# GpSimd's programs of a graph network kernel: loops written out, index columns read from the table itself

## The diff under test

All loops of the GpSimd programs are written out, and each indirect DMA reads its index column in the full table (`idx_src`, `idx_dst`, `idx_node`, `idx_lvl`, `idx_out`). The copies into `ring_idx` and their waits are gone. The rows of the node table land in `info_flat` at once, without the small tile and its copy; GpSimd waits for all of them at the end of the stage. The last scatter no longer waits for the slot's previous scatter before it goes on to the next group. The other engines' programs stay as they are.

```diff
--- before.py
+++ after.py
@@ -103,7 +103,7 @@
     return isinstance(it, int) and it == n - 1
 
 
-def staggered(engine, n, plan, body, tail=1, before=None, drain=True):
+def staggered(engine, n, plan, body, tail=1, before=None, drain=True, rolled=True):
@@ -123,7 +123,7 @@
     head = min(2, n)
     for i in range(1, head):
         tick(i)
-    if n - tail > head + 1:
+    if rolled and n - tail > head + 1:
         with engine.Fori(head, n - tail) as i:
             tick(i)
         head = n - tail
...
@@ -812,24 +809,15 @@
 
             @block.gpsimd
             def _(pool):
-                def ask_rows(ids, g, p, count):
-                    pool.tensor_copy(ring_idx[:, p, :], ids[:, bass.ds(g * G, G)]).then_inc(idx_copied, 1)
-                    pool.wait_ge(idx_copied, count)
-                    pool.sem_inc(ring_free, 1)
+                for g in range(NG):
+                    p = g % 2
+                    wait(pool, rows_out[p], 16 * (g // 2))
                     for k in range(G):
+                        t = g * G + k
                         pool.indirect_dma_start(
                             out=extra[:, 4 + p, k * P:(k + 1) * P], out_offset=None, in_=x,
-                            in_offset=bass.IndirectOffsetOnAxis(ap=ring_idx[:, p, k:k + 1], axis=0),
+                            in_offset=bass.IndirectOffsetOnAxis(ap=idx_src[:, t:t + 1], axis=0),
                         ).then_inc(rows_in[p], 16)
-
-
-                def pair(i):
-                    for p in range(2):
-                        wait(pool, rows_out[p], 16 * i)
-                        ask_rows(idx_src, 2 * i + p, p, 2 * i + (p + 1))
-                pair(0)
-                with pool.Fori(1, NG // 2) as i:
-                    pair(i)
                 for p in range(2):
                     pool.wait_ge(rows_out[p], 8 * NG)
 
@@ -837,49 +825,31 @@
 
                 pool.wait_ge(node_out, 16)
 
-                def ask_info(it, j, tiles):
+                def ask_info(group, tiles):
                     for k in tiles:
+                        t = group * G + k
                         pool.indirect_dma_start(
-                            out=ring_info[:, j, k, :], out_offset=None, in_=node_dram,
-                            in_offset=bass.IndirectOffsetOnAxis(ap=ring_idx[:, j, k:k + 1], axis=0),
-                        ).then_inc(info_in[j], 16)
-
-                def take_ids(group, j):
-                    pool.tensor_copy(ring_idx[:, j, :], idx_node[:, bass.ds(group * G, G)]).then_inc(idx_copied, 1)
-
-                def keep_info(it, j):
-                    pool.wait_ge(info_in[j], 16 * G * it + 16 * G)
-                    pool.sem_inc(ring_free, 1)
-                    pool.tensor_copy(info_flat[:, bass.ds((US * it + j) * G, G), :], ring_info[:, j, :, :]
-                                     ).then_inc(info_copied, 1)
+                            out=info_flat[:, t, :], out_offset=None, in_=node_dram,
+                            in_offset=bass.IndirectOffsetOnAxis(ap=idx_node[:, t:t + 1], axis=0),
+                        ).then_inc(info_in, 16)
 
                 for j in range(US):
-                    take_ids(j, j)
-                for j in range(US):
-                    pool.wait_ge(idx_copied, NG + j + 1)
-                    ask_info(0, j, range(G))
+                    ask_info(j, range(G))
 
                 def dense(stage, it, j):
-                    if stage == "keep":
-                        keep_info(it, j)
-                        take_ids(US * it + (US + j), j)
                     if stage == "ask0":
-                        pool.wait_ge(idx_copied, it * US + (NG + US + j + 1))
-                        pool.wait_ge(info_copied, it * US + (j + 1))
-                        pool.sem_inc(ring_free, 1)
-                        ask_info(it, j, (0, 1))
+                        ask_info(US * it + (US + j), (0, 1))
                     if stage == "ask1":
-                        ask_info(it, j, (2, 3))
+                        ask_info(US * it + (US + j), (2, 3))
                     if stage == "ask2":
-                        ask_info(it, j, (4, 5, 6))
+                        ask_info(US * it + (US + j), (4, 5, 6))
                     dense_chain.pool(pool, stage, it, j, ring_free)
 
                 def source(stage, it, j):
-                    if stage == "join" and first(it):
-                        keep_info(DENSE_IT, j)
                     source_chain.pool(pool, stage, it, j, ring_free)
 
-                dense_then_source(pool, dense, source)
+                dense_then_source(pool, dense, source, rolled=False)
+                pool.wait_ge(info_in, 16 * 2 * NG * G)
...
@@ -1151,17 +1119,14 @@
                     else:
                         b, ids, source, to, arrived = IN[j], idx_lvl, table, rows[IN[j]], gathered
                         wait(pool, summed, n + (1 - IN_BACK[j]))
-                    pool.sem_inc(passed, 1)
-                    pool.tensor_copy(ring_idx[:, b, :], ids[:, bass.ds(n * G, G)]).then_inc(idx_copied, 1)
-                    pool.wait_ge(idx_copied, n + 1)
-                    pool.sem_inc(passed, 1)
                     for k in range(G):
+                        t = n * G + k
                         pool.indirect_dma_start(
                             out=to[:, k * P:(k + 1) * P], out_offset=None, in_=source,
-                            in_offset=bass.IndirectOffsetOnAxis(ap=ring_idx[:, b, k:k + 1], axis=0),
+                            in_offset=bass.IndirectOffsetOnAxis(ap=ids[:, t:t + 1], axis=0),
                         ).then_inc(arrived[b], 16)
 
-            staggered(pool, N_IT, PLAN, body)
+            staggered(pool, N_IT, PLAN, body, rolled=False)
...
@@ -1280,24 +1244,16 @@
 
         @block.gpsimd
         def _(pool):
-            def body(it):
-                for j in range(US):
-                    if not (isinstance(it, int) and it == 0):
-                        pool.wait_ge(pe_s[j], PE_.at(it - 1, "turn_z"))
-                        pool.sem_inc(ring_free, 1)
-                    pool.tensor_copy(ring_idx[:, j, :], idx_lvl[:, bass.ds((US * it + j) * G, G)]
-                                     ).then_inc(idx_copied, 1)
-                    pool.wait_ge(idx_copied, US * it + j + 1)
-                    pool.sem_inc(ring_free, 1)
-                    for k in range(G):
-                        pool.indirect_dma_start(
-                            out=B(j, 1)[:, k * P:(k + 1) * P], out_offset=None, in_=table,
-                            in_offset=bass.IndirectOffsetOnAxis(ap=ring_idx[:, j, k:k + 1], axis=0),
-                        ).then_inc(rows_in[j], 16)
-
-            body(0)
-            with pool.Fori(1, IT) as it:
-                body(it)
+            for g in range(NG):
+                it, j = g // US, g % US
+                if it:
+                    pool.wait_ge(pe_s[j], PE_.at(it - 1, "turn_z"))
+                for k in range(G):
+                    t = g * G + k
+                    pool.indirect_dma_start(
+                        out=B(j, 1)[:, k * P:(k + 1) * P], out_offset=None, in_=table,
+                        in_offset=bass.IndirectOffsetOnAxis(ap=idx_lvl[:, t:t + 1], axis=0),
+                    ).then_inc(rows_in[j], 16)
@@ -1576,25 +1532,15 @@
         if level == 5:
             @block.gpsimd
             def _(pool):
-                def body(it):
-                    for j in range(US):
-                        if not (isinstance(it, int) and it == 0):
-                            pool.wait_ge(stored[j], STORES * it)
-                            pool.sem_inc(rows_final, 1)
-                        pool.tensor_copy(ring_out[:, j, :], idx_out[:, bass.ds((US * it + j) * G, G)]
-                                         ).then_inc(idx_ready, 1)
-                        pool.wait_ge(idx_ready, US * it + j + 1)
-                        pool.wait_ge(dve_s[j], it * DVE_.n + DVE_.n)
-                        pool.sem_inc(rows_final, 1)
-                        for k in range(G):
-                            pool.indirect_dma_start(
-                                out=out, out_offset=bass.IndirectOffsetOnAxis(ap=ring_out[:, j, k:k + 1], axis=0),
-                                in_=B(j, 3)[:, k * P:(k + 1) * P], in_offset=None,
-                                bounds_check=N - 1, oob_is_err=False).then_inc(stored[j], 16)
-
-                body(0)
-                with pool.Fori(1, IT) as it:
-                    body(it)
+                for g in range(NG):
+                    it, j = g // US, g % US
+                    pool.wait_ge(dve_s[j], it * DVE_.n + DVE_.n)
+                    for k in range(G):
+                        t = g * G + k
+                        pool.indirect_dma_start(
+                            out=out, out_offset=bass.IndirectOffsetOnAxis(ap=idx_out[:, t:t + 1], axis=0),
+                            in_=B(j, 3)[:, k * P:(k + 1) * P], in_offset=None,
```

(27 more changed lines are left out.)

## The program it belongs to

```python
def gcn(x):      # two layers, each with its own gamma and beta
    norm = deg_row[row]**-.5 * deg_col[col]**-.5 * edge_weight
    h = x + segment_sum(norm[:, None] * x[row], col)
    return elu(layernorm(h) * gamma + beta)
def relational(x):
    obj = x @ W_obj.T + b_obj
    msg = relu(obj[src] + (edge_attr @ W_rel.T + b_rel) + obj[dst])
    return relu(segment_sum(msg, dst))
def sage(x):     # two layers, a relu between them
    agg = segment_sum(x[src], dst) / max(deg, 1)
    return x @ W_self.T + agg @ W_neigh.T + b
def light(x):
    return segment_sum(x[row] * norm2[:, None], col)
x = layernorm(x + gcn(x))
x = layernorm(x + relational(x))
x = layernorm(x + sage(x))
x = layernorm(x + light(x))
```

## Baseline

| | |
|---|---|
| median of 3 executions | 4692.05 us (4691.77 to 4702.56) |
| profiled execution | 4688.68 us, span 4687.0 us |
| PE, PEld busy | 72%, 64% |
| DVE, ACT busy | 59%, 51% |
| POOL busy | 54%, 2484 instructions |
| instruction queues q8, q14 | 0.2%, 0.0% of the DMA engines' span |

### Profiler output for the unedited kernel

The page is one execution under the profiler, slowest core; times in us unless marked ns, Lnnn a source line. Parts: engine busy times, 40 slices in busy tenths (PEclk is TensorE's granted clock), DMA queues, the critical chain, the costliest instruction groups (busy, mean ns, idle before and its releaser), DMA issues. The chain is left out here.

```text
span 4687.0 us, 69769 instructions
## 1 busy us (share of the span) xinstructions
PE 3373.9 (72%) x24672; PEld 3003.6 (64%) x24672; DVE 2759.6 (59%) x3531; ACT 2406.3 (51%) x3788; POOL 2510.1 (54%) x2484
## 2 busy tenths in 40 slices
PE   6805999997998676677758677667698767777452
PEld 6805888876777565666658577666566657666442
DVE  6904888886887565556648422765524656566421
ACT  0005999996998454566547322255445543365110
POOL 5767777772333377247722575057504760277476
PEclk9957999998999788888889789888898888888765
DMA  2241222224775587755469476854495549754541
GB/s 61 78 117 49 72 72 72 75 75 151 251 251 196 167 256 233 227 176 170 160 195 258 145 230 207 276 187 166 134 268 179 170 146 273 235 169 161 160 136 56
DMA packets 676479, 780.12 MB, mean 166 GB/s; under 512 B 73823, under 2 KB 529201, under 8 KB 676280
## 3 DMA queue, kind: packets, MB, share of 16 engines
q1 hardware_dynamic: 588024, 663.44, 44.1%
q0 software_dynamic: 62720, 101.20, 8.4%
q10 hardware_dynamic: 25536, 12.85, 0.9%
HBM read 467.64 MB, written 312.10 MB: 166 GB/s over the span
## 5 line engine op out<-in xcount | busy, mean ns | idle before, releaser
L1159 POOL DMA_INDIRECT buf<-level,ring_idx x784 | 834.9, 1065 | 302.4 <-issue 213.1
L220 PE MATMUL psum<-center,buf 128*128 128x128 f32 x5880 | 752.5, 286 | 168.7 <-ACT buf L279 126.0
L220 PEld LDWEIGHTS psum<-center,buf 128*128 128x128 f32 x5880 | 723.7, 201 | 216.1 <-ACT buf L279 142.8
L348 DVE TENSOR_REDUCE small<-buf 128x7 f32<-128x896 f32 x560 | 595.2, 1079 | 410.8 <-ACT buf L284 386.9
L211 PE MATMUL psum<-ident,buf 128*128 128x128 f32 x4312 | 620.4, 291 | 223.3 <-DVE buf L342 94.5
L211 PEld LDWEIGHTS psum<-ident,buf 128*128 128x128 f32 x4312 | 521.0, 150 | 284.4 <-DVE buf L342 130.6
L312 ACT ACTIVATE buf<-psum,cols 128x896 f32<-128x896 f32 x560 | 594.2, 1098 | 125.2 <-PE psum L211 117.3
L342 DVE TENSOR_TENSOR buf<-psum,small 128x896 f32<-128x896 f32 x448 | 478.8, 1083 | 61.9 <-ACT small L304 59.7
L284 ACT ACTIVATE buf<-psum 128x896 f32<-128x896 f32 x420 | 383.5, 920 | 215.1 <-PE psum L220 205.1
L842 POOL DMA_INDIRECT ring_info<-node,ring_idx x392 | 401.1, 1023 | 113.0 <-issue 105.9
L279 ACT COPY buf<-psum 128x896 f32<-128x896 f32 x140 | 126.5, 904 | 453.2 <-DMA extra<-in_x_dram,ring_idx 314.5
(11 more groups left out here) (186 smaller groups left out, 6535.4 us busy)
## 6 DMA issues: line engine op xcount, KB each, us to landing
level<-buf SPq DMA_DIRECT2D x280, 448.0 KB, 3.3
extra<-sums SPq DMA_DIRECT2D x168, 448.0 KB, 4.2
buf<-level SPq DMA_DIRECT2D x168, 448.0 KB, 5.0
sums<-extra SPq DMA_DIRECT2D x140, 448.0 KB, 4.4
buf<-in_x_dram SPq DMA_DIRECT2D x112, 448.0 KB, 3.3
out_dram<-buf SPq DMA_DIRECT2D x112, 448.0 KB, 2.5
buf<-match SPq DMA_DIRECT2D x108, 448.0 KB, 5.5
extra<-match SPq DMA_DIRECT2D x60, 448.0 KB, 5.6
```

The lines of the kernel that those rows point to most:

```text
L220: mm = pe.matmul(ps(j)[:, at], B(j, k)[:, at], m, start=not bias, stop=not bias or last_of_bank(t))
L348: step(dve.tensor_reduce(small[:, j, 4 if last else 0, :], wide(B(j, 5 if last and not source else 2)), AX_X, ALU.add))
L1159: pool.indirect_dma_start(out=to[:, k * P:(k + 1) * P], out_offset=None, in_=source, in_offset=bass.IndirectOffsetOnAxis(ap=ring_idx[:, b, ...
```

## On the chip

Run time went down by 4.0%.

The changed kernel takes 4503.65 us (4501.55 to 4505.61, 4 executions) against 4694.99 us (4691.77 to 4702.56): 0.9598 of the time before, 95% interval 0.9586 to 0.961, or 191 us less.

What follows compares the result with a forecast made beforehand. GpSimd's list of indirect DMAs was taken to bound the kernel wherever it gathers or scatters. Savings of 30 (first gather), 26 (relational), 28 (scatter) and 120 us (five levels) sum to 204 us, giving 4488 us, between 4445 and 4550.

Steps and rivals of the forecast that it cites:

- GpSimd's pace bounds the gathers: Wherever the kernel gathers or scatters, GpSimd's list of indirect DMAs was said to bound it; GpSimd hardly waits for others.
- the long stage from 358 to 1545 us: Stage said to be bound by TensorE and ScalarE, so that what GpSimd saves there should not show.
- 24 us for each of the five levels beside node groups: Five gathers beside node groups: 24 us saved each, 120 us together, other engines with 100 us idle taking up part.
- 26 for the relational one: Relational gather: 26 us saved, from some 28 us of copies and the 22.8 us wait behind them.
- 28 for the scatter: Scatter: 28 us saved, from some 30 us of copies and the 24.8 us wait behind them.
- the price of a boundary: Copy and wait per group in the four gathers by level: 119 us over 112 groups, 1.06 us each.
- 30 us for the first gather: First gather: 30 us saved, from some 29 us of copies and the 22.9 us wait for them.
- 204 us forecast: Whole kernel: total saving expected from the first gather, relational gather, scatter and five levels beside node groups.
- copy and wait are what costs: Per group, one copy of seven columns and the wait behind it go, all together 235 us of GpSimd's time.
- written out code costs and brings nothing: GpSimd's written out loops: code must be fetched, but no cost expected, since issue gaps match those of looped gathers.

## Afterwards

### Why the prediction was right in time and place, and where its steps missed

**The main cause.** The 191 us came off GpSimd's list of indirect DMAs, which sets the pace of all eight passes: the seven gathers and the scatter. At the boundary between two groups of seven DMAs stood a copy (0.20 us with VectorE idle) and a gap (0.81 us); an ordinary issue gap (0.30 us) took their place, 0.71 us less for each of 28 groups in a pass. Most of that, 0.54 us, was neither the copy nor the loop, but the increment of an unused semaphore between the wait for the copy and the next DMA: with it the trace has the wait in a record of GpSimd's sequencer (POOLq), 0.02 us long, and the next DMA starts 0.76 us after it. With all copies and waits in place and only that increment removed from a kernel with its loops written out, the gap fell to 0.27 us and the time from 4686.33 to 4559.49 us. Some 24 of these 127 us are shorter DMAs in the first gather (196 times 1.132 against 1.011 us); the rest, 103, fits 0.54 us for 28 groups in each of seven passes, 106. The remaining 56 us down to 4503.65 are copies and waits. In the profiled executions the six gathers behind the first gave 45 us of it; there a copy takes 0.28 us on average beside the other engines and its gap 0.27, against the 0.30 us, which makes 42. The scatter gave 20.5 us (0.71 for each of 28 groups). The first gather gave nothing: it took 267.1 us with copies and without the increment, and 271.2 in the changed kernel, whose DMAs there are longer again.

**That GpSimd's pace bounds the gathers: right.** With the copies out of the five gathers beside node groups alone, 99 us of the 191 appeared; with the first gather alone changed, 37 us. In the last gather beside node groups of the changed kernel VectorE's waits for gathered rows fell from 73.8 to 53.4 us, and the stage from 343.9 to 323.1.

**That the long stage from 358 to 1545 us would show nothing: right.** It took 1191.1 us before and 1191.3 after, though GpSimd's copies in it are gone too.

**24 us for each of the five levels beside node groups, 26 for the relational one, 28 for the scatter: too much in sum.** They measured 19.2, 21.7, 27.5, 15.6 and 20.8 us, 104.8 for the 120, then 18.8 and 23.5. The step that failed is the price of a boundary: it took 1.06 us as saved in full and left the issue between the DMAs as it was, at 0.27 us for each. That 0.27 is the sum of the issue gaps divided by all seven DMAs of a group, but only six of them had such a gap, of 0.30 us. Without the copy the seventh gets one too: in the four gathers by level 20.4 us of the 118.7 us of copies and waits came back so, and GpSimd waited 7 us longer for TensorE (18.9 us, from 11.7). In the relational level GpSimd needed 22.9 us less for its pass, and the work behind it began only 17.1 us sooner (VectorE's `extra<-psum`, 299.0 and 281.9 us after the pass began). In the scatter a boundary cost 0.21 + 0.90 us and costs 0.30, which for 28 groups is the 23 us measured; so the wait for the slot's previous scatter, which the change also dropped, is not needed to explain it.

**30 us for the first gather: too little, it was 40.7.** Its copies were worth 20, as in the other passes. The other 20 came from shorter DMAs, 196 times 1.157 against 1.056 us, which no step had. While VectorE runs its short comparisons (busy 156.5 of 160 us from 40 to 200 us in the kernel before), a DMA of GpSimd took one of a few lengths in the nine kernels with float16 numbers, 1.40, 1.08 or 1.01 us, against 0.94 us with VectorE idle. That the two misses partly cancel, 204 us forecast against 191, is luck.

**That copy and wait are what costs: incomplete.** The profile names the copy as what ended the idle time, and the sum follows it. The increment in that gap is in no row of the timeline or the groups. Put back with its wait, but without the increment, the copy cost only 0.17 us a group in the first gather with VectorE idle.

The trace does have a record of it under POOLq, on the increment's line, and its operands name both the semaphore waited for and the one increased. In the kernel before, at a boundary of the first gather, and in all of that gather:

```profile
L818 POOLq EVENT_SEMAPHORE  x1: 17/17/17, 320.7 to 320.7; - x1
...
L818 POOLq EVENT_SEMAPHORE  x28: 17/17/17, 45.7 to 349.1; - x28
```

The copy there ends at 320.69 us, the record starts 0.03 us later and lasts 0.02 us, and the next DMA starts at 321.50, 0.76 us after the record's end. So it is for all 28 groups of the first gather, all 140 of the five gathers beside node groups and the 28 of the relational one (0.76 us in the median, 1.08 at most). With the increment gone the record is gone too: in all 196 groups of these seven gathers the wait is among the operands of the first DMA, which starts 0.27 us after the copy in the median. With the increment put back into the changed kernel, without copies, the record lies well ahead of its group's first DMA, 4.7 us in the median in the first gather and 12.2 us in the others, and the gap is the ordinary 0.30 us; in 16 of 168 groups the DMA starts 0.75 to 0.91 us after it. In the scatter, where the increment was removed as well, the wait for the copy stands with a MOVE of the sequencer before the DMA, and the gap is 0.80 us.

So the increment's own 0.02 us is not what costs. What goes with the long gap in the gathers is where the wait stands: in a record of the sequencer ahead of the DMA, 0.76 us, or with the DMA itself, 0.27 us behind the copy. Nothing here shows why, and it is not so everywhere: beside the node groups of the kernel before, where such records lie between the copy and the DMA too, 13 of 14 DMAs for rows of the node table started 0.15 or 0.16 us after the copy, and one 0.81.

**That written out code costs and brings nothing: right.** Loops alone written out gave 0.9993 of the time before (0.9981 to 1.0005). The prediction says that such code must be fetched: of the two instruction queues q8 stayed at 123 packets, and q14 went from 76 to 86 there and to 79 in the changed kernel.

**What stays open.** Which length the DMAs of the first gather settle in. A copy for each group gave 1.40 us in five kernels (in three of them 1.02 us from about 180 or 190 us on), but 1.01 in the one with copies read by the DMAs and no increment; without copies it was 1.08 in two and 1.02 in one. The whole gather took between 264 and 312 us over these kernels. Neither copies, nor waits, nor the place of the index columns sorts them; the phase of the two engines against each other is an argument that wasn't tried. A stage can also differ by more than the effects told here without a known cause: the one of level 4, with the same instructions in it, took 480.4 us in the changed kernel and 467.4 in the one with the idle copies in its first gather. So the saving of a single level is known less well than the sum.

### What to carry to other kernels

Where an engine's list of short instructions sets the time, price the boundary between groups by the gap before and the gap that will stand there afterwards, since the ordinary issue gap comes back (0.30 us here). Look at what stands in the source between a wait and the next instruction: an increment that nobody waits for, in no row of the timeline, cost some 100 us here, more than the copies beside it. Look for the sequencer's records by source line, and see which record has the wait: in the gathers here the DMA came 0.76 us after it where it was the sequencer's, and 0.27 us after the copy where it was the DMA's own. Where the profile names one instruction as the releaser, put back its neighbours one at a time before it is blamed.

### What the runs showed of the hardware

- In the seven gathers the gap between the copy waited for and the next DMA was 0.81 us in the median with a semaphore increment directly behind the wait, and 0.27 us without it. With it the wait stands in a record of the sequencer, and the DMA starts 0.76 us after that. With the increment, but no copy, the record lies 4.7 us (first gather) and 12.2 us (the five others) ahead of the DMA in the median, and the kernel took 4507.63 against 4503.65 us, intervals of the ratios overlapping.
- Beside the node groups of the kernel before 13 of 14 DMAs started 0.15 or 0.16 us after a copy, with such a wait and increment between them.
- In the scatter the wait for the copy stands with a MOVE of the sequencer, and the gap is 0.80 us without any increment.
- With VectorE idle at the end of the first gather an indirect DMA of 128 rows takes GpSimd 0.94 us and a gap of 0.30 us, in a loop or not, with the column in a tile of its own or in a table of 196.
- With float16 comparisons running back to back on VectorE such a DMA took 1.01, 1.08 or 1.40 us, steady over some 100 us. With float32 comparisons (one execution) it took 0.95 us, but one took 96.83 us, and ended 0.83 us after they had.
